# Attention pass reordered within a group on ScalarE and TensorE, and hyperbolic edge pass in double groups

### What does this kernel compute?

```python
# layer 0: attention over incoming edges (and self loops), 8 heads of 32
e = a_src[src] + a_dst[dst];  e = where(e > 0, e, 0.2 * e)
ex = exp(e - segment_max(e, dst)[dst])
alpha = ex / segment_sum(ex, dst)[dst]
out = segment_sum(h[src] * alpha, dst)

# layer 2: hyperbolic convolution, curvature 1
X, Y, V = |x_dst|^2, |x_src|^2, x_dst . x_src
sub = mobius_add(-x_dst, x_src)          # a combination of x_dst and x_src with factors from X, Y, V
msg = 2 / lam(x_dst) * artanh(|sub|) * sub / |sub| * edge_weight
agg = segment_sum(msg, dst)
u = mobius_add(x, tanh(lam(x) * |agg| / 2) * agg / |agg|)   # then matvec, bias, relu, ...
```

### Which lines change?

In the attention pass the same operations are issued in another order: ScalarE makes the complement of the one-hots and opens the transposed one-hots between the evacuations of the previous group, and takes the exponential of the weights after them; TensorE issues the sums of tiles 0 and 1, then four spreads without sums between, then the look-ups, and so on. In the hyperbolic pass the chain of coefficients runs once for 16 tiles instead of 8, with 38 operations; every linked step of it is followed by one addition of the group before or, once those 16 are done, by one dot product of the next. The copy of the looked-up node's own norm moves from VectorE to ScalarE. The weight of an edge goes into its one-hot (128x125) instead of into its row (128x256), and the factor of the destination node is applied once per node afterwards. Sums have two PSUM banks instead of four, look-ups four instead of three. The loops are laid out in full. The norm ahead of the pass no longer transposes its result, whose place holds the one-hots. The new code of the hyperbolic pass is shown without the lines that it replaces, which stand above.

```diff
-                def open_one_hots(q):
+                def other_nodes(q):
                     act.wait_ge(selected, q.n + 1)
                     if q.since(2):
                         act.wait_ge(spread, (q.n - 1) * G)
                     act.activation(other_node[:, q.slot % 2], onehot_b[:, q.slot % 2], ACT.Copy, bias=1.0, scale=-1.0)\
                        .then_inc(others, 1)
+                def open_one_hots(q):
                     act.wait_ge(turned, q.n + 1)
                     if q.since(2):
                         act.wait_ge(looked_up, q.n - 1)
                     act.copy(onehot_t[:, q.slot % 2],
                              S.ps[:, 6, :].bitcast(BF16)[0:P, :].rearrange("p (t e) -> p t e", e=128))\
                        .then_inc(opened, 1)
...
+                def widen_one_hots(q):
+                    act.wait_ge(selected, q.n + 1)
                     if q.since(U):
                         act.wait_ge(summed, (q.n - U + 1) * G)
                     act.copy(onehot[:, q.slot], onehot_b[:, q.slot % 2]).then_inc(widened, 1)
-                pipeline(act, (1, evacuate(range(H))), (2, factors), (1, evacuate(range(H, H + 2))), (2, weigh),
-                         (1, evacuate(range(H + 2, G))), (0, shorten), (0, open_one_hots))
+                pipeline(act, (1, evacuate(range(H))), (2, factors), (0, other_nodes), (1, evacuate(range(H, H + 2))),
+                         (0, open_one_hots), (1, evacuate(range(H + 2, G))), (2, weigh), (0, shorten),
+                         (0, widen_one_hots))
...
-                def both(tiles):
-                    return (stage for t in tiles for stage in ((1, spread_tile(t)), (3, sum_of(t))))
-
-                pipeline(pe, *both(range(H)), (2, look_up), (0, turn_one_hots), *both(range(H, G)))
+                def spreads(*tiles):
+                    return [(1, spread_tile(t)) for t in tiles]
+                def sums(*tiles):
+                    return [(3, sum_of(t)) for t in tiles]
+                pipeline(pe, *sums(0, 1), *spreads(0, 1, 2, 3), (2, look_up), *sums(2, 3), (0, turn_one_hots),
+                         *spreads(4, 5), *sums(4, 5), *spreads(6, 7), *sums(6, 7))
         var_ready, root_ready = sem("var_ready"), sem("root_ready")
...
-def coefficients(c, dve, b, X, Y, V, w, ask):
+def coefficients(c, dve, b, X, Y, V, w, own_share, ask):
...
-    c.step(ts(A, A, 1.0, None, ALU.add))
+    c.step(ts(own_share, A, -1.0, None, ALU.add))
...
-    c.step(stt(A, A, -1.0, cw, ALU.mult, ALU.mult))
-    c.link(tt(B, B, cw, ALU.mult))
-    return A, B
...
-    FILL_EVERY = 2
-    COEF = 41
+    W = 2 * G
+    NS = NT // W
+    RING = 3
+    COEF = 38
...
-            nodes = ctx.enter_context(nc.sbuf_tensor("hyp_nodes", [P, NB, D + 8], F32))
+            nodes = ctx.enter_context(nc.sbuf_tensor("hyp_nodes", [P, NB, D + 1], F32))
...
-                X, V = mb("X", [128, 2, G]), mb("V", [128, 2, G])
-                Y, wts = mb("Y", [128, 2, G]), mb("wts", [128, 2, G])
-                cols = mb("cols", [128, 2, 13, G])
-
-                LB = 3
+                rows = mb("rows", [128, RING, W, D + 1])
+                onehot_b = mb("onehot_b", [128, RING, W, P], BF16)
+                room = S.xT[:].rearrange("p k n -> p (k n)")
+                weight_of = room[:, 0:W * P].rearrange("p (t e) -> p t e", e=P)
+                onehot_t = room[0:P, W * P:W * (P + 128)].rearrange("p (t e) -> p t e", e=128)
+                X, V = mb("X", [128, 2, W]), mb("V", [128, 2, W])
+                Y, wts = mb("Y", [128, 2, W]), mb("wts", [128, 2, W])
+                cols = mb("cols", [128, 2, 13, W])
...
+                def bank_of(t):
+                    return S.ps[:, 4 + t % LB, 0:D + 1]
...
+                        for t in range(G):
+                            pool.indirect_dma_start(
+                                out=rows[:, k % RING, (n % 2) * G + t, :], out_offset=None, in_=S.rows_c,
+                                in_offset=bass.IndirectOffsetOnAxis(ap=ends[:, n * G + t:n * G + t + 1], axis=0))\
+                                .then_inc(gathered[u], 16)
...
+                    def select(k):
+                        if k >= RING:
+                            dve.wait_ge(turned, 2 * (k - RING + 1))
+                            dve.wait_ge(weighed, (k - RING + 1) * W)
+                        dve.tensor_tensor(onehot_b[:, k % RING], bc_mid(S.iota[:, 0:P], W),
+                                          bc(local[:, k * W:(k + 1) * W], P), ALU.is_equal).then_inc(selected, 1)
+                    def columns(k):
+                        dve.tensor_copy(wts[:, k % 2], S.edge_w[:, k * W:(k + 1) * W]).then_inc(columns_in, 1)
+                        dve.tensor_copy(Y[:, k % 2], rows[:, k % RING, :, D]).then_inc(columns_in, 1)
+                    def dot(k, t):
+                        n = k * W + t
+                        if t % G == 0:
+                            dve.wait_ge(gathered[(2 * k + t // G) % (2 * RING)], 16 * G * (k // RING + 1))
+                        dve.wait_ge(own_in, n + 1)
+                        if n >= 2:
+                            dve.wait_ge(dotted, n - 1)
+                        dve.tensor_tensor_reduce(junk[:, t % 2, :], bank_of(t)[:, 0:D], rows[:, k % RING, t, 0:D],
+                                                 1.0, 0.0, ALU.mult, ALU.add, V[:, k % 2, t:t + 1]).then_inc(dotted, 1)
+                    def add(k, t, b):
+                        n = k * W + t
+                        dve.wait_ge(summed, n + 1)
+                        if n >= 1:
+                            dve.wait_ge(added, n)
+                        here = S.acc[:, bass.ds(b, 1), 0:D + 1].rearrange("p a c -> p (a c)")
+                        dve.tensor_tensor(here, here, S.ps[0:P, t % 2, 0:D + 1], ALU.add).then_inc(added, 1)
+                    def coefs(k):
+                        h = k % 2
+                        sums = [lambda t=t, b=b: add(k - 1, t, b) for t, b in enumerate(blocks_of(dve, k - 1))] \
+                            if k >= 1 else [None] * W
+                        dots = [lambda t=t: dot(k + 1, t) for t in range(W)] if k + 1 < NS else []
+                        gaps = iter(sums + dots)
...
+                        c = Chain(dve, coef_step, k * COEF)
+                        c.meanwhile = fill
...
+                            dve.wait_ge(act_done, k * 3 + asked[0])
+                        dve.wait_ge(columns_in, 2 * (k + 1))
+                        dve.wait_ge(dotted, (k + 1) * W)
+                        dve.wait_ge(own_in, (k + 1) * W)
+                        coefficients(c, dve, lambda j: cols[:, h, j, :], X[:, h], Y[:, h], V[:, h], wts[:, h],
+                                     rows[:, k % RING, :, D], ask)
                         dve.sem_inc(ready, 1)
                         for work in gaps:
+                            if work:
+                                work()
+                        if k + 1 < NS:
+                            columns(k + 1)
                         assert c.n == COEF, c.n
...
+                    select(0)
+                    for t in range(W):
+                        dot(0, t)
+                    columns(0)
+                    for k in range(NS):
+                        if k + 1 < NS:
+                            select(k + 1)
+                        coefs(k)
+                    for t, b in enumerate(blocks_of(dve, NS - 1)):
+                        add(NS - 1, t, b)
...
+                    def open_half(k, half):
+                        act.wait_ge(turned, 2 * k + half + 1)
+                        if k >= 1:
+                            act.wait_ge(looked_up, (k - 1) * W + (half + 1) * G)
+                        act.copy(onehot_t[:, half * G:(half + 1) * G, :],
+                                 S.ps[:, 2 + half, :].bitcast(BF16)[0:P, :].rearrange("p (t e) -> p t e", e=128))\
+                           .then_inc(opened, 1)
+                    def own(k, t):
+                        n = k * W + t
+                        act.wait_ge(looked_up, n + 1)
+                        act.copy(X[:, k % 2, t:t + 1], bank_of(t)[:, D:D + 1]).then_inc(own_in, 1)
+                    def weigh(k, t):
+                        if t == 0:
+                            act.wait_ge(ready, k + 1)
+                        if k >= 1:
+                            act.wait_ge(summed, (k - 1) * W + t + 1)
+                        act.activation(weight_of[:, t, :], onehot_b[:, k % RING, t, :], ACT.Copy,
+                                       scale=cols[:, k % 2, 11, t:t + 1]).then_inc(weighed, 1)
+                    def answer(k, n):
+                        func, out, in_, scale = jobs[3 * (k % 2) + n]
+                        act.wait_ge(act_ask, k * 3 + n + 1)
+                        act.activation(out, in_, func, scale=scale).then_inc(act_done, 1)
+                    for half in range(2):
+                        open_half(0, half)
+                    for t in range(W):
```

(138 more changed lines are left out.)

7 lines of the change are left out of this document (1 added, 6 removed).

### What did one profiled run look like?

How to read it: one execution, slowest core, us unless ns; L and a number is a source line. 1 busy time by engine, 2 the same in 40 slices (tenths; PEclk the granted TensorE clock), 3 DMA queues, 4 the chain that set the end, 5 groups by cost and what they waited for, 6 DMA issues and landing times. The chain is left out here.

```text
span 8360.1 us, 93896 instructions
## 1 busy us (share of the span) xinstructions
PE 5418.6 (65%) x22602; PEld 3839.7 (46%) x22603; DVE 4285.2 (51%) x12524; ACT 2310.9 (28%) x4457; POOL 3574.4 (43%) x3280
## 2 busy tenths in 40 slices
PE   2884677777369677688956666339965555654571
PEld 1553555555246445455534444226644433432561
DVE  9002777777822577653557777751134444443003
ACT  1222544444112233221114444213322212220220
POOL 4767766666531277500014444000017737741430
PEclk9997877777669898897977666659987777775886
DMA  2443433333221466500012222000013323321332
GB/s 56 119 113 88 121 99 100 101 99 100 57 83 34 71 183 181 142 1 8 10 39 67 60 63 59 6 8 12 11 37 99 101 56 99 102 65 56 115 119 70
DMA packets 412747, 629.02 MB, mean 75 GB/s; under 512 B 160612, under 2 KB 281544, under 8 KB 412427
## 3 DMA queue, kind: packets, MB, share of 16 engines
q0 software_dynamic: 176192, 350.67, 16.6%
q1 hardware_dynamic: 236234, 275.07, 10.9%
HBM read 483.04 MB, written 141.49 MB: 75 GB/s over the span
## 5 line engine op out<-in xcount | busy, mean ns | idle before, releaser
L747 POOL DMA_INDIRECT conv_rows<-rows_b,end_dst x832 | 828.2, 995 | 1388.9 <-SPq L2477 1136.0
L779 DVE TENSOR_TENSOR acc<-acc,ps 125x257 f32 (+1 forms) x1664 | 702.2, 422 | 774.1 <-PE ps L2523 570.8
L2523 PE MATMUL ps<-conv_rows,conv_weight_of 128*125 128x256 f32 x1664 | 627.5, 557 | 540.2 <-DMA conv_rows<-rows_b,end_dst 328.3
L747 POOL DMA_INDIRECT hyp_rows<-rows,end_dst x416 | 415.0, 998 | 958.0 <-SPq L2038 491.5
L2523 PEld LDWEIGHTS ps<-conv_rows,conv_weight_of 128*125 128x125 f32 x1664 | 472.4, 291 | 695.4 <-issue 424.2
L311 POOL DMA_INDIRECT records_src<-by_src_edge_stage,by_src_edge_slot x400 | 561.5, 1404 | 501.7 <-DMA by_src_edge_stage<-edge_rows 382.7
L747 POOL DMA_INDIRECT gat_rows<-rows,end_dst x416 | 511.9, 1231 | 315.3 <-PE ps L1050 193.2
L980 ACT CAST xT<-ps 125x1024 bf16<-125x1024 f32 x416 | 420.5, 1012 | 718.3 <-PE ps L1037 672.6
L475 POOL DMA_INDIRECT records_dst<-front_back,front_dst_addr x400 | 503.7, 1259 | 264.3 <-issue 264.3
L1362 PE MATMUL ps<-xT,experts_w 128*128 128x500 f32 (+1 forms) x1344 | 546.6, 544 | 58.1 <-DMA experts_w<-in_L_ffn_w 33.4
L747 POOL DMA_INDIRECT mpnn_rows<-rows_b,end_src x416 | 460.3, 1106 | 285.5 <-POOLq L1554 151.7
(11 more groups left out here) (573 smaller groups left out, 10756.8 us busy)
## 6 DMA issues: line engine op xcount, KB each, us to landing
mpnn_edge<-records_src SPq DMA_DIRECT2D x104, 512.0 KB
edge_rows<-front_edge_ring SPq DMA_DIRECT2D x100, 503.9 KB
by_src_edge_stage<-edge_rows SPq DMA_DIRECT2D x100, 503.9 KB
xT<-in_L_ffn_w SPq DMA_DIRECT2D x68, 512.0 KB
conv_rows<-rows_b,end_dst POOLq DMA_INDIRECT x832, 2.8
front_attr<-in_edge_attr SPq DMA_DIRECT2D x100, 125.0 KB
rows_b<-acc SPq DMA_DIRECT2D x3, 3125.0 KB
second_w<-in_L_ffn_w SPq DMA_DIRECT2D x1, 8192.0 KB
```

The costliest lines, as they stand in the source:

```text
L747: pool.indirect_dma_start(out=rows[:, n % U, t, :], out_offset=None, in_=table, in_offset=bass.IndirectOffsetOnAxis(ap=ends[:, n * G + t:n ...
L779: dve.tensor_tensor(here, here, S.ps[0:P, t % banks, 0:width], ALU.add).then_inc(added, 1)
L2523: pe.matmul(S.ps[0:P, t, 0:D], weight_of[:, q.slot, t, :], rows[:, q.slot, t, :], start=True, stop=True).then_inc(summed, 1)
```

### How long did it take before?

| what | value |
|---|---|
| time before, median of 3 (range) | 8359.17 us (8357.26 to 8359.27) |
| profiled execution, its own time | 8361.8 us |
| its span in the profile | 8360.1 us |
| granted TensorE clock, mean | 0.791 |
| stretch of the attention pass, 820 to 2212 us | PE busy 967.68 us, DVE 1048.12, ACT 591.88, POOL 927.85; clock 0.79 |
| stretch of the hyperbolic pass, 4347 to 5285 us | PE busy 604.60 us, DVE 703.29, ACT 436.19, POOL 415.04; clock 0.70 |

### What was predicted before the run?

VectorE was taken to set the hyperbolic pass's pace and be busy for most of each attention period. Savings of 155 us (hyperbolic) and 10 us (attention) from 8359 gave about 8194 us, range 8110 to 8290.

### What happened to the run time?

Run time went down by 3.5%.

The changed kernel takes 8062.37 us (median of 8 runs, 8050.2 to 8072.24) beside 8353.81 us for the kernel before (median of 8). The ratio is 0.9651, with a 95% interval of 0.9641 to 0.9662: 291 us less. The profiled execution took 8055.8 us.

A forecast was written before the change was run, and what follows sets the result against it.

The forecast's parts named there:

- the terms for the chain and the copies: Hyperbolic pass, VectorE, per 16 tiles: one chain less saves 7.0 us, three more operations 0.5 us, 16 copies removed 2.5 us.
- I take 0.2 us a group, 10 us: Attention pass: of VectorE's 1.5 us a group waiting for sums, 0.2 us is won, as sums 2 and 3 come later.
- That is 10 us less work in 34.9: Hyperbolic pass: VectorE does 10 us less work for 16 tiles, which took 34.9 us as two groups.
- I give 3 us back: Hyperbolic pass, 16 tiles: additions wait for selection, transposes, opening and weighing, with two sum banks; 3 us lost, period 28 us.
- Fill, drain and scaling: Hyperbolic pass: filling and draining in double groups costs some 20 us, scaling the accumulator once per node 5 us.
- The way to the other side: Hyperbolic pass: TensorE at low clock, 64 matmuls near 0.5 us, over 36 us for two groups, about 8420 us; slower: 0.05.

### Why was the prediction wrong?

The forecast was 8194 us, faster by 165 us; the kernel took 8062 us, faster by 291. Direction and place were right, the size was not: one term, the attention pass's, was far too small, one, for laying out the loops, was missing altogether, and the terms for the chain and the copies were too large. In the hyperbolic pass 16 tiles were to take 28 us instead of 34.9, 6.9 less; they took 26.3, 8.6 less, of which the flat loops, which the forecast had at nothing, are 4.3. What it did count came to 4.3 us and not to 6.9.

**The main cause of the outcome** has three parts, each shown by a run, and each known to within 15 to 20 us. Laying out the loops of the hyperbolic pass, done alone in the kernel before, brought 113 us. One chain of small operations for 16 tiles with every gap filled, instead of two with half of them filled, is worth 126 us: with that put back the kernel took 8188.8 us. TensorE's order in the attention pass, done alone, brought 77 us. What else changed in the hyperbolic pass costs about 21 us: the span of the pass went from 929.6 us to 818.9 with flat loops alone, 840.2 with everything but the single chain, and 711.3 with the change whole. In those 21 us the wait for sums rose from 3.7 to 5.8 us for 16 tiles (86.5 us in 715, 129.9 in 700), while the copies and six small steps left VectorE; no run splits them further. Together 113 + 126 + 77 - 21 = 295 us, beside 291 measured. (The loops were laid out in the old code only; the new code in a loop was not tried.) After the pass, scaling the accumulator per node lengthened the stretch to the next phase from 71.0 to 77.5 us. Ahead of it the norm without transposes won nothing that shows: from the last sum of the edge pass before this one to its first gather the trace has 822.8 us before and 821.9 after, and the six other runs, with either form of the norm, 821.3 to 824.4.

**The missing term: the loops.** The forecast counted operations and took the periods of the old code as the cost of its operations, without a term for code laid out in full. The turns of the loop alone were 28.0 us of idle in 825 us of the trace, put down to "issue" ahead of the selection of a group's nodes, and went unread:

```profile
L762 DVE TENSOR_TENSOR hyp_onehot_b<-iota,local_dst 128x1000 bf16<-128x1000 f32 x46 | 55.1, 1197 | 28.0 <-issue 28.0
```

They are only a quarter of it: with flat loops a group took 15.3 us instead of 17.4, of which 0.6 us are turns and 0.3 us shorter waits for sums, and 1.3 us lie in the spacing of instructions, half of it between each copy of an own norm and its dot product (median start to start 0.156 us in the loop, 0.069 in flat code). When the loops were then laid out alone, 31 us were expected, for the turns, and 113 came. The Trainium skill's page "Runtime: NRT & Kernel Launch", in "Instruction fetch mechanics", says that a taken branch can stall on fetching its target and that kernels prefer full unrolling where possible; the idle at the turns, up to 3.0 us, agrees with a stall there, while the spacing inside the loop body is not what that sentence covers.

**Attention: "I take 0.2 us a group, 10 us".** The forecast named the right wait, 60.8 us of VectorE's idle for sums in 1040 us, 1.5 us a group, and then took a seventh of it, on the argument that the sums of tiles 2 and 3 would now come later. They came in time: the additions of these two tiles waited 0.04 and 0.70 us before and 0.23 and 0.03 us after, and that of tile 5 0.47 before and 0.03 after (means over all groups). The idle ahead of the additions fell to 1.5 us in 940 us, a group to 24.6 us from 26.0, and the new order of both engines alone brought 81 us, that of TensorE alone 77. The wait was whole to be won, because it was a matter of order: TensorE had stood at the sum of tile 2, which waited for a bank, and the spread behind it, and the sum of tile 3 behind that, started late. In the kernel before (L1050 are the sums, two matmuls a tile, L1034 and L1037 the spreads, L964 an addition):

```profile
1501.68 1.24 PE L1050 MATMUL ps<-gat_rows,gat_onehot 128*125 128x264 f32 x2 [4.87 <-DVE acc L964]
1502.72 1.06 PE L1034 MATMUL ps<-gat_far,gat_other_node 128*125 128x512 bf16 x2
1503.57 1.06 PE L1037 MATMUL ps<-ident_b,gat_short 128*125 128x128 bf16 x8
1504.42 0.89 PE L1050 MATMUL ps<-gat_rows,gat_onehot 128*125 128x264 f32 x2
...
1505.42 0.43 DVE L964 TENSOR_TENSOR acc<-acc,ps 125x264 f32 x1 [0.81 <-PE ps L1050]
```

TensorE's other wait, 69.0 us for the complement one-hots, went with the same edit, but it had not held VectorE up directly: the first addition of a group waited 0.06 us before. TensorE's idle ahead of sums has not even shrunk, 228.3 us in 1040 us before and 261.4 in 940 after; it lies where nobody waits for it.

**"That is 10 us less work in 34.9".** For the chain 7.5 us were counted; by the run with two chains and half of the gaps filled it is about 6.5 us of VectorE's time, of which 1.6 us return as wait for sums, so 4.9 us a double group. A step's busy time of 0.17 us is not what it adds to the pace. Behind another step that it does not wait for it starts 0.08 us later, as here in the kernel after; where it waits for the one ahead and nothing fills the gap, 0.19 us later (the most frequent value in the kernel before):

```profile
4616.24 0.17 DVE L1938 TENSOR_TENSOR hyp_cols<-hyp_X,hyp_cols 128x16 f32<-128x16 f32 x1
4616.32 0.17 DVE L1939 SCALAR_TENSOR_TENSOR hyp_cols<-hyp_V,hyp_cols 128x16 f32<-128x16 f32 x1
```

The other 2.5 us, for 16 copies at their 0.155 us, were wrong in size: back on VectorE in the flat code they lengthened a double group by 0.75 us in the trace, and the kernel took 8062.8 us, as with them on ScalarE. Only inside the loop did the next instruction start 0.16 us behind such a copy. That a step would cost the same for 16 columns as for 8 was right, 170 ns against 172 (a reciprocal 247 against 196).

**"I give 3 us back"**, for the additions that now wait for selection, transposes, opening and weighing. Right in size: the wait for sums went from 4.2 us (99.4 us in 825, times 34.9) to 7.4 us for two groups. But it is not a side effect. In single groups the same new code cost 7.9 us of idle in every group of 20.2, and the kernel took 8429 us, more than before the change; its hyperbolic pass alone took 1064 us instead of 930. Doubling is what makes this order pay.

**Fill, drain and scaling.** 20 us were allowed for filling and draining. Span less the periods of all groups is 929.6 - 52 x 17.43 = 23 us before and 711.3 - 26 x 26.26 = 28 us after, so 5 us were lost. The 5 us for scaling per node were 6.5.

**The way to the other side**, TensorE at its low clock with its matmuls near 0.5 us each, did not come about: sums took 0.32 us of busy time each and look-ups 0.28. The granted clock rose from 0.70 in the pass to 0.89, while TensorE's busy share rose from 66% (541.52 us in 825) to 80% (478.36 in 600); that the one brought the other is likely, and no run shows it. In the one double group read instruction by instruction, the four look-ups after the stall were what ran mostly at the low level.

### What carries over to other kernels?

Before a change that also lays out a loop is costed, give the loop a term of its own: read the idle under "issue" at its turns, and compare the start-to-start spacing of the same two instructions in looped and in flat code, over many pairs, since here the spacing was worth twice as much as the turns. A wait of the engine that sets the pace, for an engine that is itself blocked by the order of its own queue, can be won whole by reordering that queue, as here 1.5 us a group. Work done once per group, a chain or a stall of the pipeline, can be made rarer by doubling the group; here the new code with the stall paid for every 8 tiles was slower than the old.

### What did the runs show of the hardware that was not expected?

- The same copy and dot product on VectorE start 0.156 us apart inside the loop and 0.069 us apart in flat code (medians of 375 and 371 pairs); a group of about 75 VectorE instructions took 17.4 and 15.3 us.
- A copy of 128 x 1 out of PSUM, 0.155 us by its row, lengthened the pass by only 0.05 us each (19 us for 416, from one trace of each kernel) when put on VectorE in flat code; the next instruction started 0.069 us behind it (median).
- In one double group, after 3.03 us of idle, TensorE did 16 transposes with the clock granted in full, and the eight matmuls of look-up after them took 3.68 us at a mean granted clock of 0.60: the low clock fell on the work that the first sum waited for.
